# Mixture-of-experts kernel: another order of TensorE's work in the first expert stage, and expert numbers loaded one iteration ahead

**Profiler page.** The page is one execution under the profiler, slowest core; times in us unless marked ns, Lnnn a source line. Parts: engine busy times, 40 slices in busy tenths (PEclk is TensorE's granted clock), DMA queues, the critical chain, the costliest instruction groups (busy, mean ns, idle before and its releaser), DMA issues.

```text
span 833.7 us, 13305 instructions
## 1 busy us (share of the span) xinstructions
PE 598.2 (72%) x3919; PEld 486.3 (58%) x3919; DVE 461.8 (55%) x940; ACT 225.1 (27%) x492; POOL 446.7 (54%) x420
## 2 busy tenths in 40 slices
PE   1936878888858999999999053555228888888840
PEld 1713544555538999999999042222127777777730
DVE  6499787878762643333334387577304545444532
ACT  3511000000012444443333054245113333333310
POOL 8593888877700336766433460678733334333334
PEclk9986799999997999999999557699559999999975
DMA  9810100000024698888875800111334555555538
GB/s 296 347 84 0 33 32 30 29 30 23 29 91 149 199 303 263 233 248 226 243 234 163 208 1 0 38 48 42 94 97 125 149 158 149 165 159 154 164 91 231
DMA packets 78564, 111.69 MB, mean 134 GB/s; under 512 B 10393, under 2 KB 54210, under 8 KB 78114
## 3 DMA queue, kind: packets, MB, share of 16 engines
q1 hardware_dynamic: 67920, 91.54, 37.0%
q0 software_dynamic: 8640, 17.84, 6.2%
q10 hardware_dynamic: 1938, 1.47, 0.7%
HBM read 81.44 MB, written 29.37 MB: 133 GB/s over the span
## 4 chain that ended last, share of the span: by engine, by line
PE 57%; DVE 17%; POOL 11%; issue 7%; DMA 4%; ACT 2%; SPq 2%; POOLq 0%; DVEq 0%; ACTq 0%
PE ps L664 18%; PE ps L651 16%; POOL sorted_tokens L419 9%; PE ps L656 8%; PE ps L550 3%; PE ps L551 3%; PE ps L640 2%; DVE scr L1123 2%; PE ps L591 2%; PE ps L590 1%; DVE scr L1093 1%; DVE scr L1084 1%; DMA y0y<-results 1%; SPq L337 1%; DVE st L926 1%
## 5 line engine op out<-in xcount | busy, mean ns | idle before, releaser
L425 POOL DMA_INDIRECT results<-scr x142 | 137.3, 967 | 253.7 <-DVE scr L1177 252.4
L419 POOL DMA_INDIRECT sorted_tokens<-xn,dst x128 | 136.8, 1069 | 38.3 <-issue 33.5
L651 PE MATMUL ps<-scr,y0y 128*128 128x128 f32 x1136 | 152.9, 279 | 0.0
L651 PEld LDWEIGHTS ps<-scr,y0y 128*128 128x128 f32 x1136 | 141.0, 195 | 0.0
L1158 DVE TENSOR_TENSOR scr<-ps,scr 128x512 f32<-128x512 f32 x71 | 49.1, 691 | 107.7 <-PE ps L656 105.6
L664 PE MATMUL ps<-big,scr 128*128 x568 | 81.9, 287 | 26.9 <-issue 25.1
L664 PEld LDWEIGHTS ps<-big,scr 128*128 128x128 f32 x568 | 68.7, 191 | 42.3 <-issue 42.3
L1163 DVE TENSOR_TENSOR scr<-ps,b1T 128x512 f32<-128x512 f32 x71 | 49.1, 691 | 62.4 <-PE ps L651 62.4
L866 ACT ACTIVATE scr<-scr 128x512 f32<-128x512 f32 x71 | 44.7, 630 | 124.9 <-DVE scr L1163 124.9
L656 PE MATMUL ps<-scr,y0y 128*128 128x128 f32 x568 | 76.7, 279 | 0.0
L664 PE MATMUL ps<-dw,scr 128*128 x568 | 75.5, 276 | 0.7 <-DVE scr L1177 0.7
(11 more groups left out here) (208 smaller groups left out, 977.6 us busy)
## 6 DMA issues: line engine op xcount, KB each, us to landing
y0y<-in_gu SPq DMA_DIRECT2D x71, 512.0 KB, 4.7
y0y<-in_w SPq DMA_DIRECT2D x71, 256.0 KB, 3.2
scr<-sorted_tokens SPq DMA_DIRECT2D x142, 65.0 KB, 2.8
sorted_tokens<-y0y SPq DMA_DIRECT2D x2, 4095.0 KB, 17.3
y0y<-results SPq DMA_DIRECT2D x8, 512.0 KB, 7.2
y0y<-results SPq DMA_DIRECT2D x16, 256.0 KB, 5.3
results<-scr POOLq DMA_INDIRECT x142
x<-in_x SPq DMA_DIRECT2D x4, 512.0 KB, 8.1
```

What stands on the lines that cost most here:

```text
L419: pool.indirect_dma_start(lists[l], bass.IndirectOffsetOnAxis(ap=dst[l][k][:, t:t + 1], axis=0), xn[:, t * ROW:(t + 1) * ROW], None).then_ ...
L425: pool.indirect_dma_start(res_d, bass.IndirectOffsetOnAxis(ap=xg[n % NXG][:, TAG:TAG + 1].bitcast(u32), axis=0), yb[n % NYB], None).then_i ...
L651: ins = mm(bank[n % 2][:, cols(fc)], ws[n % NWS][:, cols(fc)], xgT[n % NXT], start=True, stop=True)
```

**Starting point.**

- time, median of 3 runs: 830.66 us (826.95 to 831.01)
- profiled execution, its own time: 835.88 us
- span of that execution: 833.7 us
- mean granted TensorE clock: 0.884 of full
- TensorE matmul busy: 598.2 us (72%)
- VectorE busy: 461.8 us (55%)
- ScalarE busy: 225.1 us (27%)
- GpSimd busy: 446.7 us (54%)

**Computes.**

```python
# first layer (E = 8, F = 512, top 2)
gu = jnp.einsum('th,efh->etf', x, gate_up_w)
gate, up = (gu[..., :F], gu[..., F:])
hact = up * jax.nn.gelu(gate, approximate=False)
expert_out = jnp.einsum('etf,ehf->eth', hact, down_w)
out = jnp.einsum('eth,te->th', expert_out, combine)
...
# second layer
h = jax.nn.gelu(jnp.einsum('bsd,edf->ebsf', x, W1) + b1[:, None, None, :], approximate=False)
eo = jnp.einsum('ebsf,efd->ebsd', h, W2) + b2[:, None, None, :]
out = jnp.einsum('ebsd,bse->bsd', eo, comb)
...
xn = _layernorm(x, axis=-1)
x = x + _L0_attn_ref(xn, ...) + _L0_ffn_ref(xn, ...)
xn = _layernorm(x, axis=-1)
x = x + _L1_attn_ref(xn, ...) + _L1_ffn_ref(xn, ...)
```

**Patch.** In the first stage, up becomes a function of its own, called behind down, so that TensorE's order is gate of block n, transposition of block n + 2, down of block n - 1, up of block n. In both stages the expert number that down needs is loaded into TensorE's register at the end of the iteration in front (the first ahead of the loop) instead of right ahead of down. In the first iterations of the first stage, the rest of the attention work on TensorE keeps its place behind these. No other engine's code is touched.

```diff
                 def expert(n):
                     return pe.value_load(bex[l][0:1, n - first:n - first + 1], min_val=0, max_val=E - 1)
 
+                e = {}
+
                 def up(n):
 
                     pe.wait_ge(xgT_ready, n + 1)
...
                     for fc in range(FC):
                         ins = mm(bank[n % 2][:, cols(fc)], ws[n % NWS][:, cols(fc)], xgT[n % NXT], start=True, stop=True)
                     ins.then_inc(gate_psum, 1)
-                    if l == 0:
-                        after(pe, hT_ready, n - 1)
-                        for fc in range(FC):
-                            ins = mm(bank[2 + n % 2][:, cols(fc)], ws[n % NWS][:, cols(FC + fc)], xgT[n % NXT],
-                                     start=True, stop=True)
-                        ins.then_inc(up_psum, 1)
+
+                def second(n):
+
+                    after(pe, hT_ready, n - 1)
+                    for fc in range(FC):
+                        ins = mm(bank[2 + n % 2][:, cols(fc)], ws[n % NWS][:, cols(FC + fc)], xgT[n % NXT],
+                                 start=True, stop=True)
+                    ins.then_inc(up_psum, 1)
...
                 pe.wait_ge(blocks_ready, l + 1)
+                e[first] = expert(first)
                 load_xpose(first)
                 load_xpose(first + 1)
                 for b in range(NBLK + 1):
...
                         up(n)
                     if b + 2 < NBLK:
                         load_xpose(n + 2)
+                    if l == 0 and b == 2:
+                        pe.wait_ge(sums_ready, B)
+                    if b >= 1:
+                        down(n - 1, e.pop(n - 1))
+                    if l == 0 and b < NBLK:
+                        second(n)
                     if l == 0 and b == 0:
                         xpose_out(B - 1)
                         pe.wait_ge(state_ready, B * (TPS - 1))
-                    if l == 0 and b == 2:
-                        pe.wait_ge(sums_ready, B)
-                    if b >= 1:
-                        down(n - 1, expert(n - 1))
                     if l == 0 and b == 1:
                         project(B - 1, 0)
                         project(B - 1, 1)
+                    if b + 1 < NBLK:
+                        e[n + 1] = expert(n + 1)
```

**Forecast.** The prediction took TensorE as never idle in the first expert stage and idle 25.8 us before down in the second. It summed 830.7 + 35 - 21 = 845 us, range 828 to 860 us.

**Effect.** New time over old: 1.0192, so slower.

| | before | after |
|---|---|---|
| time, median of 4 runs each | 830.84 us (826.95 to 836.15) | 848.46 us (840.91 to 850.74) |
| profiled execution, its own time | 835.88 us | 849.57 us |
| span of that execution | 833.7 us | 847.2 us |
| mean granted TensorE clock | 0.884 | 0.885 |

The ratio is 1.0192 with a 95% interval of 1.0106 to 1.0278: the kernel is slower, and whether by 2% stays open. The span grew by 13.5 us. In the numbers of after, gate is L653, up L660, down L668, and VectorE's product L1167, its last eviction step L1186; L640 is still the transposition.

A forecast was written before the change was run, and what follows sets the result against it.

The forecast's parts named there:

- a loss of 35 us in the first expert stage: First expert stage: down newly waits for VectorE's eviction behind the product, 0.5 us a block over 70 blocks, 35 us lost.
- a gain of 21 us in the second: Second expert stage: expert load moved behind down runs beside down's work, gaining 0.3 us a block over 70 blocks, 21 us.
- the two mechanisms: First stage: down waits for VectorE's eviction, 35 us lost; second stage: the expert load leaves down's path, 21 us gained.
- The size of the wait: First stage, before down: 0.35 us eviction alone, to 0.6 us with 0.25 us until TensorE's weight load; 0.5 us taken.
- The load in the first stage: First stage before the change: the expert load before down hides in TensorE's queue, and TensorE is never idle.
- The strongest way to the other side: First stage waits only 0.35 us (25 us), second gains 0.45 us a block (32 us): 824 us; faster overall had 0.13.

**Why the prediction was right.**

The forecast was a slower kernel at 845 us, as a loss of 35 us in the first expert stage and a gain of 21 us in the second. Measured were 848.46 us against 830.84 us, a ratio of 1.0192 (1.0106 to 1.0278), and in the traces a loss of 35 us and a gain of 22 us. Both the direction and the two mechanisms held.

**The main cause: in the first expert stage, the new order puts VectorE's eviction of a down result on TensorE's path.** TensorE had no idle time in this stage before. Down of a block may start only when the results of all blocks before it are evicted. VectorE makes the gate-times-up product of a block first and evicts the previous result behind it. With up moved behind down, the previous result has long been finished, but VectorE waits for up to end, makes the product (0.69 us) and only then evicts (0.34 us), while TensorE has just gate and one transposition (1.0 us) to fill the time. TensorE then stands idle for 0.51 us in each block, a block takes 3.3 us instead of 2.8, and the stage 241.5 us instead of 206. With the order alone changed, the first stage took the same 241.5 us and the kernel 869.96 us; with VectorE's two calls swapped in the changed kernel, so that it evicts while up runs, the stage fell to 216 us and the kernel to 823.04 us. Of the 35 us, the swap gives back 25. The other 10 us fit the 0.15 us a block by which down still begins later than without a wait, now behind the product. In the changed kernel without the swap, a fixed address for down took 10 us off the stage, so the address may be part of what remains; the two were not tried together.

The two alternating places of the down result don't help, since they are two halves of one PSUM bank and the kernel waits for all earlier evictions. The Trainium skill, "PSUM — Partial Sum Buffer", section "PSUM bank collisions raise a hardware error", says that a TensorE write and a VectorE read that overlap in time in one bank and the same 32-partition quadrant raise an error even at disjoint columns, and that the guard should go by bank and quadrant, not by address. No run here took that wait away, so none shows it.

**The size of the wait.** The prediction gave bounds, 0.35 us for the bare eviction and 0.6 us with another 0.25 us for TensorE to resume, and took 0.5 us. Measured was 0.51 us, as 0.25 us and 0.26 us: the eviction's record begins 0.09 us before the product's ends, so its 0.34 us reach only 0.25 us beyond it. The prediction took the eviction as beginning only when the product ends; it gave no reason for 0.5 us within its bounds, so that it came this close is in part luck. The time to resume was as read from the last blocks of the second stage before (0.25 us). It isn't all a wait's own: with down at a fixed address it fell to 0.11 us and the stage to 231.3 us.

**The load in the first stage.** The prediction held that the expert load hides in TensorE's queue there. In time it costs next to nothing in both places: with only the load moved the first stage took 206.5 us, against 206 us before, and with only the order changed the stage was as long as with both. The Trainium skill, "TensorE: Matmul & The Clock Gate", in its opening table, gives TensorE's queue a depth of 64 instructions; that fits a load that costs nothing while queued matmuls run, though no run here counts the depth.

**The second stage.** The prediction held that the load delays down behind the eviction of the transposed tokens, that some 0.7 us of that delay can be hidden, and that a block gains half of it, since the chain of waits from one down reaches the down two blocks on. The traces bear this out. The lag from the end of the token eviction to down is 1.10 us before and 0.42 us after, in the mean over some 60 blocks of each, 0.68 us less. In the blocks read, the rest of the chain takes the same time before and after, 3.98 us and 3.99 us, and two blocks take 5.05 us before and 4.38 us after. That is 0.34 us a block, and the mean over the stage is 0.31 us (2.54 us against 2.23 us from one down to the next). The forecast of 0.3 us a block, 21 us, met 22 us in the changed kernel and 24 us with the load moved alone. In front of the next gate TensorE now idles for about 0.2 us a block; in the rows read, gate is not on this chain.

**What the sum missed.** The stretch between the stages, in which the change only adds one register load at the end, grew by 1.4 us. The load isn't the reason, since the stretch took 161.0 us with the order alone and 159.7 us, as before, with the load alone; the reason stays open. And the second stage of two kernels with the same code for it differed by 3 us. The medians of the two parts, in one series, are -26.7 us for the load alone and +34.5 us for the order alone. Their sum, 7.8 us, is less than the 17.6 us of the result. The product of their ratios, 0.9768 and 1.0451, is 1.021, and that agrees with the 1.0192 of the whole. The medians scatter more: the kernel before took 830.84 us in one series and 835.48 us in the other, and the trace with the load alone begins the first stage 5 to 6 us earlier than the one before, though up to there just one register load was added. So the parts are better read from the stage lengths.

The strongest way to the other side, a wait of the bare 0.35 us with a gain of 0.45 us, failed in both halves: the time to resume came on top of the eviction, and the gain was 0.31 us a block by the mean.

**What to carry to other kernels.**

Where an engine is always busy, as TensorE in this first stage, moving one of its products by a place takes no work away and shifts what every other engine's fixed order makes available: for each wait of the moved and neighbouring work, find the call on the other engine that releases it, and what stands ahead of that call. If the producer's order is left as it was, check whether it still fits. Here the matching order on VectorE recovered 25 of 35 us, but the old order with only the load moved was the fastest kernel measured, at 808.74 us. A register load in front of a matmul cost nothing in the stage where TensorE was never idle (206 us with it there, 206.5 us with it moved) and some 24 us over 71 blocks in the stage where TensorE had just been released from a wait, so there it is worth issuing it early. Where a chain of waits spans two blocks, only half of what is taken out of it shows in each block.

**What the runs showed of the hardware.**

In this kernel a matmul whose operand is addressed by a register started later after a wait than one with a fixed address: 0.26 us from the end of VectorE's eviction to down's first weight load, against 0.12 us, each in the mean over 66 blocks. The lag also depended on what was waited for, in a way that I can't explain. In the kernel with VectorE's two calls swapped, with the register address, down began 0.15 us behind the product, with the eviction long over, against 0.26 us behind the eviction in the changed kernel. In the last block of that stage, where TensorE had been idle for 0.88 us, it was 0.15 us again (the product ended at 469.60, down began at 469.75). Which part of that is the instructions between wait and matmul, and which the two waits in a row, stays open.
